# Moving the expert outputs from ScalarE's queue, a bias added in halves, and last sums shared by three engines

## The chip, the cores and the metric

The kernel runs on all 8 cores of one Trainium2 chip, each with its own TensorE (PE), VectorE (DVE), ScalarE (ACT), GpSimd (POOL) and SyncE (SP), its SBUF and PSUM, and 16 DMA engines. The 64 images are split evenly: each core computes 8 of them from start to end, with all weights, and no core waits for another. The metric is the device time of the slowest core in microseconds.

## The reference

A small vision tower works on 196 tokens of 192 dimensions for each image: patches are embedded, then follow a test-time-training attention, a routed feed-forward layer, a causal attention with sinks, and a soft mixture of experts. Each of the five adds to the residual stream `h` or forms it. Only the last is touched here. Cut to what matters, with d = 192, n = 64 experts, p = 16 slots for each and a hidden width of 384:

```python
logits = einsum('bmd,npd->bmnp', x, phi_n)           # x: layer-normed tokens
D = softmax(logits, axis=1)                           # over tokens: dispatch
C = softmax(logits.reshape(bsz, m, n * p), axis=-1)   # over all slots: combine
Xs = einsum('bmd,bmnp->bnpd', x, D)
hdn = layernorm(Xs, ln_g, ln_b)
hdn = gelu(einsum('bnpd,ndh->bnph', hdn, w1) + b1)
Ys = einsum('bnph,nhd->bnpd', hdn, w2) + b2
Y = einsum('bsd,bms->bmd', Ys.reshape(bsz, n * p, d), C)
h = h + Y
```

## The kernel before

The kernel goes through its first four layers and the dispatch of the fifth in stages that pass images through all engines, up to about 568 us. The last stage, `experts_combine_stage`, goes through the experts instead: its 64 experts are taken in 16 steps of GE = 4, and every step serves all 8 images of the core. A step k, between 0 and 15, has these parts.

- SyncE loads `x` (the 4 experts' slots, 384 KB, a row for each slot and image), `w_1` and `w_2` (1,152 KB each, 9,216 bytes in each of 128 partitions). There are 4 buffers of `x` and `w_1` and 3 of `w_2`.
- TensorE transposes `x` (`turn`, L2046 to L2050), VectorE takes the transposes out with gain and shift (`take_xT`), TensorE multiplies by `w_1` (`hidden`, L2066 and L2072), ScalarE applies Gelu (L2162), TensorE multiplies by `w_2` (`output`, L2095, two halves), VectorE copies the results to `y` (`take_y`, L2197) and says so with the semaphore `y_done`.
- `move_y(k)` (L2004) carries `y` to `y_tile` by four DMAs of 96 KB, one for each expert, in rows of 768 bytes. In `y` a partition is a slot of an expert together with an image; in `y_tile` it is a slot, with the images side by side, so that the slots can be contracted over. Two steps fill one tile of 128 slots, so there are ST = 8 tiles; 4 buffers hold them.
- GpSimd adds the bias `b_2` to a filled tile for all 8 images in one instruction (L2036) and counts it in `y_ready`. For the eighth tile VectorE does it, in four parts (`add_last_bias`, L2225).
- The mixing (L2104) multiplies the combine weights of an image by the tile. Six tiles are mixed in three rounds of two tiles and 8 images: a `mix_round` is one image in one round, and two of them are placed into every step from step 5 on. The order is written out by hand. TensorE runs `turn(k + 1)`, `hidden(k)`, a mix, the first half of `output(k - 1)`, a mix, the second half. Round 0 begins in step 5, round 1 in step 9, round 2 in step 13, each at the second place of its step (in step 5 nothing stands at the first place). Round r needs tiles 2r and 2r + 1, and so `y` of step 4r + 3, whose output is finished just before step 4r + 5 begins. Tiles 6 and 7 are mixed at the end.
- `result(n)` ends the work on an image on VectorE: the last partial sum is added from PSUM (L2232), the reciprocal of the denominator is taken (L2234), and for each half t of the tokens acc * rden + H is formed (L2237). SyncE then stores the image (L2026).

SyncE's program is one list. For each k it waits for `xT_psum`, loads `x(k)`, waits for `hid_psum`, loads `w_1(k)`, waits for `out_psum` up to the output of step k - 4, loads `w_2(k - 1)`, and calls `move_y(k - 4)`:

```python
sp.wait_ge(out_psum, uses_to_output(k - W1_BUFS))
weights.load_w_2(sp, k - 1)
move_y(k - W1_BUFS)
```

ScalarE before Gelu of step k waits for the output of step k - 2, since it writes into the same buffer of `hid`. Apart from three small loads at the very start, no DMA is issued from ScalarE.

Of the kernel before, what the change touches and what calls it, by code (L numbers as in the profile page):

```python
# [8 lines left out]
ALU = mybir.AluOpType  # L9
ACT = mybir.ActivationFunctionType  # L10
# [7 lines left out]
IMAGES = ALL_IMAGES // CORES  # L18
# [3 lines left out]
TT = 2  # L22
TP = TOKENS // TT
D = 192
# [23 lines left out]
class Stage:  # L48
# [7 lines left out]
    def sem(self, name):  # L56
        return self.nc.alloc_semaphore(f"{self.name}_{name}")
# [931 lines left out]
ST = SLOTS // 128  # L989
# [883 lines left out]
GE = 4  # L1873
STEPS_E = SOFT_EXPERTS // GE
# [48 lines left out]
def experts_combine_stage(nc, a, H, ident, mix_weights, slots_dram, weights, out):  # L1923
# [4 lines left out]
    with ExitStack() as ctx:  # L1928
# [38 lines left out]
        last_mixed = sem("last_mixed")  # L1967
        acc_full = sem("acc_full")
        rden_done = sem("rden_done")
        res_done = sem("res_done")  # L1970
        out_stored = sem("stored")

        XT_A, XT_B, HIDS, OUTS = 0, 1, 2, (6, 7)
# [10 lines left out]
        def uses_to_output(k):  # L1984

            return 2 * (k + 1) + max(0, 2 * (min(k + 1, STEPS_E - 1) - FIRST_MIX) + 1)
# [3 lines left out]
        @block.sync  # L1990
        def _(sp):
            def load_x(k):

                weights.load_x(sp, slots_dram, k, x[k % W1_BUFS], x_in[k % W1_BUFS])

            def move_y(k):

                tile, first = k // 2, k % 2 * GE * PER_EXPERT
                sp.wait_ge(y_done, k + 1)
                if tile >= Y_BUFS:  # L2000
                    sp.wait_ge(mixed, (tile - Y_BUFS) // 2 + 1)
                for e in range(GE):
                    lo = first + e * PER_EXPERT
                    sp.dma_start(y_tile[tile % Y_BUFS][lo:lo + PER_EXPERT, :, 0:D], y[k % 2][:, e]).then_inc(moved[k % 2], 16)  # L2004

            for k in range(EARLY_BUFS, W1_BUFS):
                load_x(k)
            for k in range(EARLY_BUFS, W1_BUFS):
                weights.load_w_1(sp, k)
                if k < W2_BUFS:  # L2010
                    weights.load_w_2(sp, k)
            sp.dma_start(b_2[:], a["soft_b2"]).then_inc(bias_in, 16)
            for k in range(W1_BUFS, STEPS_E + 1):
                if k < STEPS_E:
                    sp.wait_ge(xT_psum, k - W1_BUFS + 1)
                    load_x(k)
                    sp.wait_ge(hid_psum, (k - W1_BUFS + 1) * 2)
                    weights.load_w_1(sp, k)
                sp.wait_ge(out_psum, uses_to_output(k - W1_BUFS))
                weights.load_w_2(sp, k - 1)  # L2020
                move_y(k - W1_BUFS)
            for k in range(STEPS_E + 1 - W1_BUFS, STEPS_E):
                move_y(k)
            for n in range(IMAGES):
                sp.wait_ge(res_done, n + 1)
                sp.dma_start(out[n].rearrange("(t p) d -> p t d", t=TT), acc[:, n, :, 0:D]).then_inc(out_stored, 16)  # L2026
            sp.wait_ge(out_stored, 16 * IMAGES)

        @block.gpsimd
        def _(pool):  # L2030
            pool.wait_ge(bias_in, 16)
            for tile in range(ST - 1):
                for b in two:
                    pool.wait_ge(moved[b], (tile + 1) * 16 * GE)
                slots = y_tile[tile % Y_BUFS][:, :, 0:D]
                nc.gpsimd.tensor_tensor(slots, slots, b_2[:, tile].unsqueeze(1).to_broadcast([128, IMAGES, D]), ALU.add).then_inc(y_ready, 1)  # L2036

        @block.tensor
        def _(pe):
# [69 lines left out]
            def mix_round(at):  # L2109

                r, n = MIXES[at]
                pe.wait_ge(y_ready, ROUNDS[r][-1] + 1)
                mix(n, out_bank(), ROUNDS[r], True, True).then_inc(out_psum, 1)

            def mix_last(n):

                if n == 0:
                    pe.wait_ge(y_ready, ST - 1)
                if n >= OUTS[0]:
                    pe.wait_ge(out_taken, USES)  # L2120
                mix(n, n, (ST - 2,), True, False)
# [28 lines left out]

        @block.scalar
        def _(act):
            act.wait_ge(vectors_in, 16)
            for k in range(STEPS_E):

                if k >= 2:
                    act.wait_ge(out_psum, uses_to_output(k - 2))
                for e in range(GE):
                    if e % 2 == 0:
                        act.wait_ge(hid_psum, 2 * k + e // 2 + 1)  # L2160
                    for m in range(HC):
                        ins = nc.scalar.activation(hid[k % 2][:, m, e], ps[0:128, HIDS + e, m * ROWS:(m + 1) * ROWS], ACT.Gelu,  # L2162
                                                   bias=b_1[:, k * GE + e, m:m + 1])
                    ins.then_inc(hid_done, 1)

        @block.vector
        def _(dve):
# [59 lines left out]
            def result(n):  # L2227
# [5 lines left out]
                dve.wait_ge(acc_full, n + 1)  # L2233
                nc.vector.reciprocal(rden[:, n], acc[:, n, :, D]).then_inc(rden_done, 1)  # L2234
                dve.wait_ge(rden_done, n + 1)
                for t in range(TT):
                    ins = nc.vector.scalar_tensor_tensor(acc[:, n, t, 0:D], acc[:, n, t, 0:D], rden[:, n, t:t + 1],  # L2237
                                                         H[:, n, t * D:(t + 1) * D], ALU.mult, ALU.add)
                ins.then_inc(res_done, 1)

            dve.wait_ge(vectors_in, 16)
            take_xT(0)
# [160 lines left out]
```

## Time and profile before

| | us |
|---|---|
| median of 3 runs (808.53 to 812.6) | 810.55 |
| the profiled execution, its own time | 809.38 |
| span of its slowest core, core 6 | 807.6 |
| spans of the other cores | 799.5 to 805.0 |

| engine | busy us | share of the span |
|---|---|---|
| PE | 709.6 | 88% |
| PE's weight loads | 634.2 | 79% |
| DVE | 486.5 | 60% |
| ACT | 318.8 | 39% |
| POOL | 162.3 | 20% |

The 40 slices of the page, each 20.2 us long, show the last stage from about the 28th on:

```
PE   4588999999989899999999999978499499799795
DVE  4446665676666488888889898877333034233227
POOL 3353364434520001111110111111001101101110
PEclk9777999999999999999999999998599699899898
DMA  9100000000000600001001000001789789699322
```

A digit is the busy share of a slice in tenths, and PEclk is the clock granted to TensorE in tenths of full speed. Times within rows count from the span's start. The time of the profiled execution is 1.8 us more than its span and 1.2 us less than the median.

### The profile page before, as it was taken

The numbers are of one execution on the slowest core, as the hardware profiler recorded it, in microseconds if no ns is written. First come the engines' busy times: TensorE is split into PE (matmuls) and PEld (weight loads), VectorE is DVE, ScalarE is ACT, GpSimd is POOL, SyncE is SP. The second block draws the span as 40 slices with busy tenths as digits, with TensorE's granted clock in tenths as the row PEclk, the third lists the DMA queues.
The fourth block names the chain that finished last, engine by engine and source line by source line (L and its number), as shares of the span: only waits on it lengthen the run. The fifth ranks groups of instructions, "written<-read, shape, count | busy, mean of one in ns | idle before, by whom it ended". The sixth has DMA issues, their size and how long they took to land.

```text
span 807.6 us, 13612 instructions; the slowest of 8 cores (799.5 to 807.6 us)
## 1 busy us (share of the span) xinstructions
PE 709.6 (88%) x5160; PEld 634.2 (79%) x5160; DVE 486.5 (60%) x1636; ACT 318.8 (39%) x868; POOL 162.3 (20%) x126
## 2 busy tenths in 40 slices
PE   4588999999989899999999999978499499799795
PEld 3366789888878687979788888867499399699795
DVE  4446665676666488888889898877333034233227
ACT  1132333343314465758485666653143122133110
POOL 3353364434520001111110111111001101101110
PEclk9777999999999999999999999998599699899898
DMA  9100000000000600001001000001789789699322
GB/s 209 39 11 1 11 11 0 11 1 1 1 1 5 241 2 2 40 1 41 40 1 41 1 40 2 40 2 59 230 258 311 217 224 269 169 250 261 79 51 70
DMA packets 28475, 65.51 MB, mean 81 GB/s; under 512 B 2641, under 2 KB 22903, under 8 KB 24024
## 3 DMA queue, kind: packets, MB, share of 16 engines
q1 hardware_dynamic: 28042, 64.49, 28.2%
q8 instruction: 41, 0.67, 0.3%
q10 hardware_dynamic: 368, 0.15, 0.1%
q14 instruction: 24, 0.20, 0.1%
HBM read 50.84 MB, written 7.50 MB: 72 GB/s over the span
## 4 chain that ended last, share of the span: by engine, by line
PE 58%; DVE 24%; POOL 6%; DMA 5%; issue 3%; ACT 1%; SPq 1%; DVEq 0%; POOLq 0%; ACTq 0%
PE exp_psum L2095 7%; PE token_psum L1399 6%; PE exp_psum L2104 5%; PE token_psum L1332 5%; PE exp_psum L2066 5%; PE token_psum L425 4%; DMA exp_y_tile<-exp_y 4%; PE token_psum L1441 3%; PE token_psum L524 3%; PE token_psum L510 3%; PE exp_psum L2072 2%; PE token_psum L91 2%; DVE ad_slot_in L1763 2%; PE token_psum L1344 2%; DVE mix_weights L1803 2%
## 5 line engine op out<-in xcount | busy, mean ns | idle before, releaser
L2162 ACT ACTIVATE exp_hid<-exp_psum,expw_vectors 128x128 f32<-128x128 f32 x192 | 51.3, 398 | 138.8 <-PE exp_psum L2072 138.8
L2104 PE MATMUL exp_psum<-exp_y_tile,mix_weights 128*98 128x193 f32 x256 | 50.5, 350 | 22.3 <-POOL exp_y_tile L2036 22.3
L1540 ACT ACTIVATE ad_weights<-token_psum,ad_npk 98x98 f32<-98x98 f32 x192 | 59.8, 392 | 16.4 <-DVE ad_npk L1689 16.3
L2104 PEld LDWEIGHTS exp_psum<-exp_y_tile,mix_weights 128*98 128x98 f32 x256 | 43.5, 176 | 25.0 <-POOL exp_y_tile L2036 23.2
L1332 PE MATMUL token_psum<-ad_kT,ad_qT 96*98 96x196 f32 (+1 forms) x384 | 63.1, 299 | 0.0
L2036 POOL TENSOR_TENSOR exp_y_tile<-exp_y_tile,exp_b 128x1536 f32<-128x1536 f32 x7 | 22.2, 3165 | 190.3 <-DMA exp_y_tile<-exp_y 190.3
L1246 POOL TENSOR_TENSOR ad_s_rstd<-ad_s_veps,ad_mhalf 128x2 f32<-128x2 f32 x32 | 22.3, 696 | 178.7 <-DVE ad_s_veps L1755 178.7
L2197 DVE COPY exp_y<-exp_psum 128x384 f32<-128x384 f32 x32 | 17.8, 558 | 62.9 <-PE exp_psum L2095 62.9
L1399 PE MATMUL token_psum<-ad_d_xnT,ad_phi 96*128 96x196 f32 x256 | 51.1, 346 | 0.6 <-ACT ad_d_xnT L1565 0.6
L510 PE MATMUL token_psum<-tm_m_xnT,tm_moe 97*96 97x196 f32 (+1 forms) x256 | 51.4, 352 | 0.0
L1441 PE MATMUL token_psum<-ad_d_xn,ad_d_weights 98*128 98x193 f32 x256 | 50.6, 336 | 0.0
L524 PE MATMUL token_psum<-tm_moe,tm_hidT 97*98 97x192 f32 (+1 forms) x256 | 47.4, 327 | 3.1 <-DVE tm_acc L864 2.1
L2095 PE MATMUL exp_psum<-expw_w,exp_hid 128*128 128x192 f32 x264 | 47.9, 335 | 0.0
L524 PEld LDWEIGHTS token_psum<-tm_moe,tm_hidT 97*98 97x98 f32 (+1 forms) x256 | 41.2, 165 | 6.4 <-issue 6.4
L1399 PEld LDWEIGHTS token_psum<-ad_d_xnT,ad_phi 96*128 96x128 f32 x256 | 44.1, 199 | 1.9 <-ACT ad_d_xnT L1565 1.9
L2095 PEld LDWEIGHTS exp_psum<-expw_w,exp_hid 128*128 128x128 f32 x264 | 45.1, 197 | 0.6
L510 PEld LDWEIGHTS token_psum<-tm_m_xnT,tm_moe 97*96 97x96 f32 (+1 forms) x256 | 43.6, 175 | 1.9
L315 POOL TENSOR_TENSOR tm_zrstd<-tm_zvar,tm_mhalf 98x24 f32<-98x24 f32 x8 | 33.3, 4162 | 57.2 <-DVE tm_zvar L733 57.2
L425 PE MATMUL token_psum<-tm_w_in,tm_xnT 96*98 96x384 f32 (+3 forms) x128 | 42.9, 489 | 2.1 <-DVEq L932 2.1
L1441 PEld LDWEIGHTS token_psum<-ad_d_xn,ad_d_weights 98*128 98x128 f32 x256 | 42.0, 192 | 1.8 <-issue 1.0
L1332 PEld LDWEIGHTS token_psum<-ad_kT,ad_qT 96*98 96x98 f32 x384 | 41.5, 166 | 1.7 <-ACT ad_weightsT L1549 0.2
L2214 DVE TENSOR_TENSOR exp_acc<-exp_acc,exp_psum 98x386 f32<-98x386 f32 x16 | 8.9, 557 | 47.1 <-PE exp_psum L2104 47.1
(250 smaller groups left out, 1576.3 us busy)
## 6 DMA issues: line engine op xcount, KB each, us to landing
expw_w<-in_soft_w SPq DMA_DIRECT2D x19, 1152.0 KB, 10.4
exp_w<-in_soft_w SPq DMA_DIRECT2D x13, 1152.0 KB, 11.0
exp_y_tile<-exp_y SPq DMA_DIRECT2D x64, 96.0 KB, 7.3
slots<-ad_slot_in SPq DMA_DIRECT2D x7, 768.0 KB, 3.2
expw_x<-slots SPq DMA_DIRECT2D x8, 384.0 KB, 8.0
exp_x<-slots SPq DMA_DIRECT2D x8, 384.0 KB, 8.6
tm_xp<-in_patches SPq DMA_DIRECT2D x8, 196.0 KB, 2.5
out<-exp_acc SPq DMA_DIRECT2D x8, 147.0 KB
```

The costliest lines, as they stand in the source:

```text
L315: nc.gpsimd.tensor_tensor(out[:], x[:], mhalf[:, 0:x.shape[1]], ALU.pow).then_inc(done, 1)
L425: mm = nc.tensor.matmul(o, xnT[f.b][0:K, c, t * TP:(t + 1) * TP], w_in[0:K, c, lo:hi], start=c == 0, stop=c == 1)
L510: mm = nc.tensor.matmul(HB[e % 2][0:DP, o * TOKENS:(o + 1) * TOKENS], w_1[0:K, c, e, o * DP:(o + 1) * DP], m_xnT[0:K, c], start=c == 0, st ...
L524: mm = nc.tensor.matmul(YB[0:TP, t * D:(t + 1) * D], hidT[e % 2][0:K, c, t * TP:(t + 1) * TP], w_2[0:K, c, e], start=c == 0, stop=c == 1)
L1332: nc.tensor.matmul(o, qT[:, g, j, t * TP:(t + 1) * TP], kT[:, g, 0:(t + 1) * TP], start=t == 0, stop=True, skip_group_check=True)
L1399: mm = nc.tensor.matmul(ps[0:128, cols_bank(n, q), s * TOKENS:(s + 1) * TOKENS], phi[:, c, (2 * q + s) * 128:(2 * q + s + 1) * 128], d_xnT ...
L1441: mm = nc.tensor.matmul(ps[0:128, sums_bank(n, q), s * (D + 1):(s + 1) * (D + 1)], d_weights[q % 2][:, t, s * 128:(s + 1) * 128], d_xn[n % ...
L1540: ins = nc.scalar.activation(weights[:, j, columns], ps[0:TP, j, columns], ACT.Exp, bias=npk[:, t, h:h + 1])
L2066: nc.tensor.matmul(out_at(m, e), w_1[k % W1_BUFS][:, e, m * 128:(m + 1) * 128], xT_a[k % 2][:, e], start=m == 0, stop=False, skip_group_ch ...
L2095: mm = nc.tensor.matmul(ps[0:ROWS, bank, parity * D:(parity + 1) * D], hid[k % 2][:, m, e], w_2[k % W2_BUFS][:, e, m], start=m == 0, stop= ...
L2104: mm = nc.tensor.matmul(ps[0:TP, bank, t * (D + 1):(t + 1) * (D + 1)], mix_weights[:, n, tile, tokens], y_tile[tile % Y_BUFS][:, n], start ...
L2162: ins = nc.scalar.activation(hid[k % 2][:, m, e], ps[0:128, HIDS + e, m * ROWS:(m + 1) * ROWS], ACT.Gelu, bias=b_1[:, k * GE + e, m:m + 1])
```

## The change

It has three parts. First, `move_y` goes from SyncE's list into ScalarE's: `move_y(k - 2)` is issued ahead of Gelu of step k, the last two after the last Gelu; SyncE keeps the loads and the stores. Second, GpSimd adds the bias of a tile in two halves of 4 images each, and a mix waits only for the half that its image lies in. Third, in `result(n)` VectorE forms the first half of the tokens only; for the second, ScalarE multiplies by the reciprocal and GpSimd adds `H`, and SyncE waits for both.

```diff
@@ block.sync
-            def move_y(k):
-                ...
                 sp.wait_ge(out_psum, uses_to_output(k - W1_BUFS))
                 weights.load_w_2(sp, k - 1)
-                move_y(k - W1_BUFS)
-            for k in range(STEPS_E + 1 - W1_BUFS, STEPS_E):
-                move_y(k)
             for n in range(IMAGES):
-                sp.wait_ge(res_done, n + 1)
+                for t in range(TT):
+                    sp.wait_ge(res_done[t], n + 1)
                 sp.dma_start(out[n].rearrange("(t p) d -> p t d", t=TT), acc[:, n, :, 0:D]).then_inc(out_stored, 16)
@@ block.gpsimd
                 for b in two:
                     pool.wait_ge(moved[b], (tile + 1) * 16 * GE)
-                slots = y_tile[tile % Y_BUFS][:, :, 0:D]
-                nc.gpsimd.tensor_tensor(slots, slots, b_2[:, tile].unsqueeze(1).to_broadcast([128, IMAGES, D]), ALU.add).then_inc(y_ready, 1)
+                for n in (0, IMAGES // 2):
+                    slots = y_tile[tile % Y_BUFS][:, n:n + IMAGES // 2, 0:D]
+                    nc.gpsimd.tensor_tensor(slots, slots, b_2[:, tile].unsqueeze(1).to_broadcast([128, IMAGES // 2, D]),
+                                            ALU.add).then_inc(y_ready, 1)
+            for n in range(IMAGES):
+                pool.wait_ge(scaled, n + 1)
+                nc.gpsimd.tensor_tensor(acc[:, n, 1, 0:D], acc[:, n, 1, 0:D], H[:, n, D:2 * D], ALU.add).then_inc(res_done[1], 1)
@@ mix_round, mix_last
-                pe.wait_ge(y_ready, ROUNDS[r][-1] + 1)
+                pe.wait_ge(y_ready, 2 * ROUNDS[r][-1] + 1 + 2 * n // IMAGES)
...
-                if n == 0:
-                    pe.wait_ge(y_ready, ST - 1)
+                pe.wait_ge(y_ready, 2 * (ST - 2) + 1 + 2 * n // IMAGES)
@@ block.scalar
+            def move_y(k):
+
+                tile, first = k // 2, k % 2 * GE * PER_EXPERT
+                act.wait_ge(y_done, k + 1)
+                if tile >= Y_BUFS:
+                    act.wait_ge(mixed, (tile - Y_BUFS) // 2 + 1)
+                for e in range(GE):
+                    lo = first + e * PER_EXPERT
+                    act.dma_start(y_tile[tile % Y_BUFS][lo:lo + PER_EXPERT, :, 0:D], y[k % 2][:, e]).then_inc(moved[k % 2], 16)
...
                 if k >= 2:
+                    move_y(k - 2)
                     act.wait_ge(out_psum, uses_to_output(k - 2))
...
+            move_y(STEPS_E - 2)
+            move_y(STEPS_E - 1)
+            for n in range(IMAGES):
+                act.wait_ge(rden_done, n + 1)
+                nc.scalar.activation(acc[:, n, 1, 0:D], acc[:, n, 1, 0:D], ACT.Copy, scale=rden[:, n, 1:2]).then_inc(scaled, 1)
@@ result
-                for t in range(TT):
-                    ins = nc.vector.scalar_tensor_tensor(acc[:, n, t, 0:D], acc[:, n, t, 0:D], rden[:, n, t:t + 1],
-                                                         H[:, n, t * D:(t + 1) * D], ALU.mult, ALU.add)
-                ins.then_inc(res_done, 1)
+                nc.vector.scalar_tensor_tensor(acc[:, n, 0, 0:D], acc[:, n, 0, 0:D], rden[:, n, 0:1], H[:, n, 0:D],
+                                               ALU.mult, ALU.add).then_inc(res_done[0], 1)
```

## Rows read from the trace of the kernel before

**Rows 1.** Waits of PE, 555 to 808 us: us in total, times, longest.

```profile
PE exp_psum L2104 <- POOL exp_y_tile L2036: 22.3, 3, 12.1
```

**Rows 2.** Chain that ended last, 622 to 646 us: start us, us, what.

```profile
625.47 13.39 DMA exp_y_tile<-exp_y
...
639.00 3.17 POOL exp_y_tile L2036
```

**Rows 3.** The same chain, 683 to 757 us, the second and third wait.

```profile
685.92 7.51 DMA exp_y_tile<-exp_y
...
740.29 7.68 DMA exp_y_tile<-exp_y
```

**Rows 4.** Timeline of PE: start us, us, what, [idle before it].

```profile
613.54 0.60 PE L2046 MATMUL exp_psum<-ident,expw_x 128*128 128x128 f32 x4
...
622.73 0.60 PE L2046 MATMUL exp_psum<-ident,exp_x 128*128 128x128 f32 x4
...
656.14 1.47 PE L2104 MATMUL exp_psum<-exp_y_tile,mix_weights 128*98 128x193 f32 x8
...
659.40 0.60 PE L2046 MATMUL exp_psum<-ident,expw_x 128*128 128x128 f32 x4
...
671.18 0.60 PE L2046 MATMUL exp_psum<-ident,expw_x 128*128 128x128 f32 x4
...
696.78 2.89 PE L2104 MATMUL exp_psum<-exp_y_tile,mix_weights 128*98 128x193 f32 x8 [5.14 <-POOL exp_y_tile L2036]
...
702.22 0.60 PE L2046 MATMUL exp_psum<-ident,exp_x 128*128 128x128 f32 x4
```

**Rows 5.** Busy time by stretch: us, PE, PEld, DVE, ACT, POOL, PEclk, DMA share, GB/s.

```profile
624.00:630.00 6.00, 6.00 (x58) 5.59 (x57) 1.81 (x6) 2.58 (x11) 0.00 (x0) 1.00 1.06 298
...
696.00:702.00 6.00, 5.22 (x19) 4.98 (x20) 0.56 (x1) 0.00 (x0) 0.73 (x1) 0.58 0.04 12
```

**Rows 6.** Line 2004, all 64 moves of y.

```profile
DMA to landing us min/median/max: 3.0/7.3/13.4
```

**Rows 7.** Timeline of ACT and SP: one issue, and Gelu of step 5.

```profile
617.57 3.36 SPq L1903 DMA_DIRECT2D exp_w<-in_soft_w  x1
...
627.42 3.20 ACT L2162 ACTIVATE exp_hid<-exp_psum,expw_vectors 128x128 f32<-128x128 f32 x12 [5.99 <-PE exp_psum L2072]
```

**Rows 8.** Timeline of SP: four moves and the next issue after them.

```profile
738.39 2.50 SPq L2004 DMA_DIRECT2D exp_y_tile<-exp_y  x4
756.98 0.33 SPq L1907 DMA_DIRECT2D expw_w<-in_soft_w  x1
```

**Rows 9.** Timeline of ACT at the kernel's start, a load from ACT's queue.

```profile
1.81 0.43 ACTq L683 DMA_DIRECT2D tm_gamma_row<-in_ttt_gamma  x1
```

**Rows 10.** DMA queues, 5.2 to 10.2 us: packets, MB, share of 16 engines.

```profile
q1 hardware_dynamic: 359, 1.17, 88.1%
q10 hardware_dynamic: 111, 0.08, 6.9%
```

**Rows 11.** DMA, 555 to 808 us: packets and sizes.

```profile
DMA packets 24114, 48.65 MB, mean 192 GB/s; under 512 B 1920, under 2 KB 20384, under 8 KB 20512
```

**Rows 12.** Line 1913 alone, the load of x at 616.9 us.

```profile
DMA to landing us min/median/max: 12.3/12.3/12.3
```

**Rows 13.** Groups of instructions on ACT and POOL: count, busy us, mean ns, idle before.

```profile
L1517 ACT COPY ad_v<-token_psum 98x192 f32<-98x192 f32 x16 | 4.3, 323 | 0.0
...
L337 POOL TENSOR_TENSOR tm_g<-tm_xh,tm_gamma 98x192 f32<-98x192 f32 x16 | 9.5, 613 | 3.2 <-DVE tm_xh L758 3.2
L343 POOL TENSOR_TENSOR tm_gx<-tm_g,tm_xh 98x384 f32<-98x384 f32 x8 | 7.9, 993 | 9.3 <-DVE tm_g L774 9.3
```

**Rows 14.** Timeline of DVE, the end of the last two images.

```profile
802.67 0.17 DVE L2234 RECIPROCAL exp_rden<-exp_acc 98x2 f32<-98x2 f32 x1
802.87 0.75 DVE L2237 SCALAR_TENSOR_TENSOR exp_acc<-exp_acc,exp_rden,h 98x192 f32<-98x192 f32 x2
...
804.12 0.17 DVE L2234 RECIPROCAL exp_rden<-exp_acc 98x2 f32<-98x2 f32 x1
```

More of the change, by code:

```diff
@@ L1969, in experts_combine_stage @@
         rden_done = sem("rden_done")
-        res_done = sem("res_done")
+        scaled = sem("scaled")
+        res_done = [sem("res_done0"), sem("res_done1")]
         out_stored = sem("stored")
@@ L1994, in load_x @@
                 weights.load_x(sp, slots_dram, k, x[k % W1_BUFS], x_in[k % W1_BUFS])
-            def move_y(k):
[L1998 to L2004, printed above, removed]
             for k in range(EARLY_BUFS, W1_BUFS):
```

## The prediction

> **What bounds the kernel now.** The change lies in the last stage, so I read the waits of TensorE there first. It waits three times for GpSimd's bias add ahead of a mix, 22.3 us in all, the longest 12.1 [rows 1]. The chain of waits then shows what the first of the three is made of [rows 2]: the last of four moves is issued at 625.47 and lands 13.39 us later, at 638.9; GpSimd adds for 3.17 us, and the mix begins at 642.2, where TensorE had been free since 630.1. The second and third wait have the same shape, with landings of 7.51 and 7.68 us [rows 3] and 5.1 us of idle time each. Each also costs clock: from the mix to the next step TensorE needs 5.44 us after a wait (696.78 to 702.22) and 3.26 without one (656.14 to 659.40) [rows 4]. The granted clock is 0.58 in that stretch, that is mostly 1.2 GHz where it is 2.4 otherwise [rows 5]. So each wait costs 2.2 us more than its length.
>
> The chain is a DMA, and the question is what the moves wait for. Alone, a move lands after 3.0 us; the median is 7.3 and the maximum 13.4 [rows 6]. The difference is what stands ahead of it on SyncE's queue: w_2, issued just before it, and older loads. The 16 DMA engines are full here, with a share of 1.06 and 298 GB/s [rows 5]. A step moves 2304 + 384 + 384 = 3072 KB, or 3.15 MB, which at that rate takes 10.6 us. TensorE needs 9.2 us for a step without mixes (613.54 to 622.73) and 11.8 with two (659.40 to 671.18) [rows 4]. Over the first steps the transfers therefore fall behind, and in later ones they just keep up. The wait of 12.1 us is where they catch up.
>
> Call t0 the moment at which TensorE ends the output of step 4r + 3 and begins the next step: 622.7, 683.0 and 737.6 for the three rounds (0.84 ahead of the first issue). It is at the first mix of the round at t0 + 7.4, + 8.7 and + 8.7. The last move lands at t0 + 16.1, + 10.5 and + 10.4.
>
> **Part 1, the moves on ScalarE's queue.** SyncE loses 64 issues, 2.5 us for the four of a step [rows 8], so x and w_1 are issued some 2.5 us earlier. By itself that gains nothing, since nobody waits for them and the DMA engines are full. ScalarE gets the 64 issues and their two waits. What is queued behind them is Gelu: it begins 4.7 us after t0 (627.42) and takes 3.2 [rows 7]. With y ready at t0 + 0.84 the four issues end at t0 + 3.4, before Gelu could begin, so they cost nothing. Were that cover gone, the next to wait for Gelu is `hidden` of the next step, at t0 + 9.2 + 0.9 for the first expert and 2 us later for the fourth; Gelu may be some 4 us late before TensorE waits. The wait for `mixed` is over before t0, since the last mix of the round it names stands ahead of that output, in step 9 or 13.
>
> What matters is how the landing changes. The trace has no move on a second queue in this stage, so I bound it. The best is a move that is alone: t0 + 6. The worst is that it lands as now, or up to 2 us later, as it now shares with loads issued behind it. The nearest rows are at the start of the kernel. ScalarE issues there a load of 73.5 KB in rows of 768 bytes at 1.81 us [rows 9] while SyncE's queue is full of large rows. Between 5.2 and 10.2 us ScalarE's queue 10 is still sending it, 111 packets with 0.08 MB, beside 359 with 1.17 MB on queue 1 [rows 10]. It has 24% of the packets but 6% of the bytes, and it is spread over five us though nothing is ahead of it on its own queue. I read this as queues that take turns by packets. And a packet is a row: 28 weight loads have 3584 rows of 9,216 bytes, beside 3602 packets over 8 KB in the stage; 16 loads of x and 64 moves make 16,384 rows of 768 bytes, most of the 18,464 between 512 B and 2 KB [rows 11].
>
> On each DMA engine a step has 8 packets of w_1, 8 of w_2, 32 of x and 32 of y. If queues take turns packet by packet, y is through when 32 packets of SyncE's queue are through. Whether these are large or small decides.
> - Round 0. At t0 x of step 7 (32 small packets) is near the head; it is issued at 616.9 and lands 12.3 us later, at 629.2 [rows 12], with w_1 and w_2 behind it. y shares with x instead of standing behind the weights: 629.2 plus y's own time, 384 KB or 1.3 us at 298 GB/s, with the receipt some 2, gives 631.2 to 632, at t0 + 9. Weights that earlier moves have pushed back may now stand ahead; for that I add 1, an estimate. Landing at 632.7, with 0.15 for the semaphore and 1.7 for half an add, the mix begins at 634.6 instead of 642.2: a wait of 4.5 instead of 12.1.
> - Round 1. At t0 w_2 is at the head, then x. y passes with 8 packets of w_2 and 24 of x, where it now passes behind the 8 alone: about 1 us later than now. Besides, the 7.6 us that the shorter first wait no longer lets through are carried along. At 1.2 (11.8 - 10.6) in each of four steps 2.8 are left, of which I charge 1 to y. It lands 2 us later, at t0 + 12.5, the half add ends 1.5 us sooner after it: a wait of 5.6 instead of 5.1.
> - Round 2. Behind w_2 no further load is issued until 756.98 [rows 8], as x and w_1 have run out. y lands as now, and the half add gives 3.6 instead of 5.1.
>
> Sum: 13.7 us of waiting instead of 22.3, a gain of 8.6, of which the halves carry 4.4. The clock losses stay in the sum: waits of 3.6 to 5.6 us are nearest to those of 5.1, which had one each.
>
> By the Trainium skill (DMA: Bandwidth & Descriptors, "Issuing engines are not separate DMA queues") DMAs started from several engines run on the same 16 DMA engines and interleave, and only the sequencer's issue time is saved. That speaks against a gain from this part; by it the sum would keep only the halves and the end of the kernel. The same page ("Queues, rings and completion order") has each engine take turns between queues at packet granularity, with 9 to 17 descriptors in a typical packet; by that, small rows would get several in a turn, and y would land earlier than I say. The start of this trace (6% of the bytes for queue 10) agrees with turns, and rather with one row in each.
>
> **Part 2, the halves.** A whole add takes 3.17 us [rows 2]. From 192 to 384 elements the same operation goes from 613 to 993 ns [rows 13], 1.98 ns for each element and 0.23 us besides, so 768 elements would take 1.75; half of 3.17 is 1.59. I take 1.7, so the first mix is released 1.47 us earlier, 4.4 in three rounds. The second half ends no later than 0.3 us after the whole did, and its first reader comes four mixes later, two steps on. Tile 6 is ready long before its use.
>
> **Part 3, the last sums.** The chain that ends the kernel is VectorE's, with a period of 1.45 us for each image (802.67 to 804.12): add, reciprocal, and two sums of 0.42 us that begin 0.34 apart, 0.75 together [rows 14]. One sum goes away, which leaves a period of 1.11; TensorE's last mixes need 0.65 an image and are ahead. Over 7 periods that is 2.4 us. For the last image ScalarE and GpSimd now come behind the reciprocal: from 804.29 - 2.4 = 801.9 on, 0.05 + 0.32 + 0.05 + 0.61 by the nearest rows [rows 13], so SyncE issues at 803.0 where it now does at 805.1: a gain of 2.1. It is 1.5 if the two take 0.55 and 0.99, and 2.7 if they are hidden. Both stay under the period.
>
> **Sum.** 8.6 + 2.1 = 10.7. Against the profiled execution, 809.38 with a span of 807.6, that gives 798.7. The median of the runs is 1.2 higher, so I forecast 799.9.
>
> **The rivals.**
> 1. *The landing doesn't change.* The DMA engines are full, and work that has to be done is only reordered. Then the halves give 4.4 and the end 2.1: 802.9, or 804.1 on the scale of the median. For it speaks the share over 1.0 [rows 5]; against it that the weights have slack and y has none, so that reordering is just what would help. It is what the first of the rules above would make of it.
> 2. *y gets half the bytes, or better.* Its 384 KB then need some 2 us more than alone and land at t0 + 8; the half add ends at t0 + 9.9, and the waits are 2.5, 1.2 and 1.2. That is 17.4, with clock losses gone at most 4.4 (two of 2.2), and 2.1 at the end: 785.5, or 786.7. If y lands as if alone, all three waits and their clock go: 22.3 + 6.6 + 2.1 = 31.0, or 779.6. Against both speaks queue 10 at the start [rows 10]; in favour, that those rows came from HBM, and these stay in SBUF. The second of the rules above, several small rows in a turn, points here.
> 3. *ScalarE's issues become the bound (slower).* An issue takes 0.6 us with room in the queue, but one took 3.36 when loads were far behind [rows 7]. If the queue of y fills as SyncE's did, Gelu stands behind four such issues. The point from which it decides is 8 us for the four: 2.5, 1.3 of free time and the 4 of Gelu's slack. At 3.36 each, 13.4 us, a step is 5.4 longer; over the four steps in which the transfers fall behind 21.6 us are added and 10.7 gained: 820.3, or 821.5. Against it: each engine's queue of y gets only 32 packets a step, SyncE's had 80.
>
> **How the numbers follow.** The forecast has 0.47, rival 1 0.18, rival 2 0.24, rival 3 0.06; 0.05 is left for losses that cancel the gain, such as an x pushed back by the moves until TensorE waits for it. The range is 785 to 805.5: it takes in the forecast with its bounds (a landing of t0 + 8 to t0 + 15 in round 0 alone gives 797.9 to 804.9), rival 1 and the nearer half of rival 2; its far end and rival 3 are left out. A measurement of this kernel can tell about 0.5%, 4 us, from no change. All cases but rival 3 and the cancelling ones are faster by more; as rival 1 has only 6.4 us, I move a little: faster 0.86, same 0.07, slower 0.07.
>
> **What would show it.** TensorE's waits for L2036 should be three, of 4.5, 5.6 and 3.6 us. The last move of step 3 should land about 7 us after its issue; under rival 1 it is 12 or more, under rival 2 5 or less in all three rounds. Loads of w_1 should land later after their issue than now. Gelu should begin 4.7 us after a step does; if later, rival 3. VectorE's last period should be 1.11 us. The forecast would be wrong most of all if small rows from SBUF do not take turns with large ones from HBM as the two kinds did at the start, or if an x that is pushed back becomes a fourth wait.

## The result, and the profile after

The changed kernel takes 807.24 us in the median of its runs, beside 810.0 for the kernel before. The ratio is 0.9956 (0.9943 to 0.997), a gain of some 3.6 us where 10.7 were forecast. The time lies outside the range of 785 to 805.5. Some executions of any of these kernels are slow ones, with a lower clock on the cores of one die: the ratios compare the others alone, and for e5 and e11 below, whose profiled execution was a slow one, the undisturbed die alone gives the same waits.

The profiled execution took 807.8 us with a span of 806.0. The page of the kernel after (core 1, its slowest; issues with KB each and median us to landing):

```profile
span 806.0 us, 13637 instructions; the slowest of 8 cores (796.4 to 806.0 us)
...
PE 709.4 (88%) x5160; PEld 634.2 (79%) x5160; DVE 484.1 (60%) x1628; ACT 323.0 (40%) x876; POOL 167.7 (21%) x141
...
q1 hardware_dynamic: 18826, 58.19, 24.2%
q10 hardware_dynamic: 9584, 6.45, 3.6%
...
L2026 POOL TENSOR_TENSOR exp_y_tile<-exp_y_tile,exp_b 128x768 f32<-128x768 f32 x14 | 23.1, 1675 | 189.6 <-DMA exp_y_tile<-exp_y 189.6
...
exp_y_tile<-exp_y ACTq DMA_DIRECT2D x64, 96.0 KB, 8.7
```

The change does what it says: y travels on queue 10, and GpSimd adds in 14 halves. But the median move lands after 8.7 us, later than the 7.3 of [rows 6]. TensorE's waits from 555 to 808 us, as the answer to [rows 1]:

```profile
PE exp_psum L2098 <- POOL exp_y_tile L2026: 24.0, 3, 10.5
```

Still three waits. Their sum is no smaller than the 22.3 of [rows 1]. It scatters from core to core (18.1 to 24.0), so I compare medians over the eight cores, of the sum and of each wait: 21.1 us before (each 10.9, 5.6, 4.7), 20.4 after (10.1, 7.4, 2.8). The second wait grew. The chain that ended last (start us, us, what) has the first and the second wait in it, as [rows 2] and [rows 3] did:

```profile
625.13 13.02 DMA exp_y_tile<-exp_y
...
638.28 1.68 POOL exp_y_tile L2026
...
683.80 11.71 DMA exp_y_tile<-exp_y
...
695.65 1.68 POOL exp_y_tile L2026
...
697.37 2.89 PE exp_psum L2098 x8
```

The add takes 1.68 instead of 3.17 us, but the landing in front of it takes 13.02 (13.39 before) in the first round, and in the second 11.71 instead of 7.51. In t0 of the prediction, the last y lands, as the median of the cores, at t0 + 14.9, + 10.9 and + 10.0 before, and + 15.6, + 14.2 and + 9.6 after. So the first and third round stayed, the second got 3.3 us later, and the halves paid for it. The timelines of SP and of ACT at the start of the second round (t0 = 680.24) show what is new:

```profile
680.43 0.33 SPq L1907 DMA_DIRECT2D expw_w<-in_soft_w  x1
680.80 0.43 SPq L1913 DMA_DIRECT2D expw_x<-slots  x1
681.28 0.50 SPq L1903 DMA_DIRECT2D expw_w<-in_soft_w  x1
```

```profile
681.09 3.42 ACTq L2154 DMA_DIRECT2D exp_y_tile<-exp_y  x4
...
684.93 3.21 ACT L2166 ACTIVATE exp_hid<-exp_psum,expw_vectors 128x128 f32<-128x128 f32 x12 [8.57 <-PE exp_psum L2066]
```

The timeline of SP at the same place in the kernel before (t0 = 683.0):

```profile
683.15 0.33 SPq L1907 DMA_DIRECT2D expw_w<-in_soft_w  x1
683.80 2.75 SPq L2004 DMA_DIRECT2D exp_y_tile<-exp_y  x4
686.60 0.62 SPq L1913 DMA_DIRECT2D expw_x<-slots  x1
687.26 0.68 SPq L1903 DMA_DIRECT2D expw_w<-in_soft_w  x1
```

The order was w_2, y, x, w_1. Now x goes out ahead of y, and w_1 ahead of three of its four moves. What that does is seen in the DMA queues of the same core, three steps earlier, where the order is the same: w_2 was issued at 645.10, x at 645.47, w_1 at 646.07, and y from 645.76 to 649.12. The stretches 645.7 to 648.3, 648.3 to 650.4 and 650.4 to 652.4 us (queue, packets, MB, share):

```profile
q1 hardware_dynamic: 47, 0.43, 66.5%
...
q1 hardware_dynamic: 78, 0.68, 103.4%
...
q1 hardware_dynamic: 420, 0.40, 72.4%
q10 hardware_dynamic: 146, 0.10, 16.8%
```

Until 650.4, 4.6 us after the first move was issued, queue 10 has sent nothing, though by then four moves had been issued. The 125 packets of queue 1 in that time hold 1.11 MB, about the bytes of w_2. Then x and y go side by side. Not all of the 4.6 us is w_2's doing. In the last steps of this kernel, where no load is in flight, the first packet of queue 10 comes 1.1 to 1.2 us after the first move's issue (by the packets in the trace). In the 35 steps, over the eight cores, in which queue 10 was empty when the moves were issued behind w_2, it comes after 3.8 to 6.4 us. So w_2 holds y back by 2.5 us or more, and y does not take turns with it. It takes turns with what is issued about when it is.

### The profile page after: what moved, and what is told of

Its sections match the earlier page's. It is cut to its first block, busy times and chain, and to the rows that moved or that the text cites. A ratio compares the mean times of both kernels' runs of the same rounds, so it can differ in the third digit from the quotient of the medians.

```text
span 806.0 us, 13637 instructions; the slowest of 8 cores (796.4 to 806.0 us)
## 1 busy us (share of the span) xinstructions
PE 709.4 (88%) x5160; PEld 634.2 (79%) x5160; DVE 484.1 (60%) x1628; ACT 323.0 (40%) x876; POOL 167.7 (21%) x141
## 4 chain that ended last, share of the span: by engine, by line
PE 59%; DVE 23%; POOL 6%; DMA 6%; issue 3%; ACT 1%; ACTq 1%; SPq 0%; POOLq 0%; DVEq 0%
PE exp_psum L2089 7%; PE token_psum L1399 6%; PE exp_psum L2098 5%; PE token_psum L1332 5%; PE exp_psum L2060 5%; PE token_psum L425 4%; DMA exp_y_tile<-exp_y 4%; PE token_psum L1441 3%; PE token_psum L524 3%; PE token_psum L510 3%; PE exp_psum L2066 2%; PE token_psum L91 2%; DVE ad_slot_in L1763 2%; PE token_psum L1344 2%; DVE mix_weights L1803 2%
## 5 line engine op out<-in xcount | busy, mean ns | idle before, releaser
L1540 ACT ACTIVATE ad_weights<-token_psum,ad_npk 98x98 f32<-98x98 f32 x192 | 59.9, 393 | 16.3 <-DVE ad_npk L1689 16.2
L2026 POOL TENSOR_TENSOR exp_y_tile<-exp_y_tile,exp_b 128x768 f32<-128x768 f32 x14 | 23.1, 1675 | 189.6 <-DMA exp_y_tile<-exp_y 189.6
L1246 POOL TENSOR_TENSOR ad_s_rstd<-ad_s_veps,ad_mhalf 128x2 f32<-128x2 f32 x32 | 22.3, 696 | 178.7 <-DVE ad_s_veps L1755 178.7
## 6 DMA issues: line engine op xcount, KB each, us to landing
expw_w<-in_soft_w SPq DMA_DIRECT2D x19, 1152.0 KB, 10.6
```

What stands on the lines that cost most here:

```text
L1540: ins = nc.scalar.activation(weights[:, j, columns], ps[0:TP, j, columns], ACT.Exp, bias=npk[:, t, h:h + 1])
```

## The experiments

The theory of part 1 that I formed on this: the time at which y's transfer starts is set by the order of issue over both queues, and by leaving SyncE's list the moves let x and w_1 past. The queue as such does nothing. Its rivals are that the second queue itself costs (or gains) something, and that the transfers are bound by bytes, so that no order helps. The ratio of each is to the kernel before. "Waits" below are medians over the eight cores, and so is each sum.

### The three parts alone

Part 1 alone: `move_y` moved as in the change, whole adds, old end.

```
# SyncE
-                move_y(k - W1_BUFS)
# ScalarE, ahead of Gelu of step k
+                    move_y(k - 2)
```

> Part 1 alone: the moves of y are issued from ScalarE's queue, bias add and last sums as before. Theory A (from the trace of the changed kernel): packets of a second queue don't pass the weights that are already with the DMA engines, and since SyncE now issues x and w_1 ahead of the moves, they also share with those. The landing gets no earlier in round 0 and later in round 1; the kernel is then 2 to 4 us slower than before (ratio 1.003 to 1.005), and the waits of TensorE for the bias add are some 27 us in all. Theory B: the part is neutral (ratio 0.999 to 1.001) and the halves or the last sums gave less than was worked out. The prediction on record had this part at 4 us faster.

Measured: ratio 1.0038 (1.0019 to 1.0057), slower by 3 us. The waits are 10.4, 8.3 and 4.2 us, in sum 23.6 instead of 21.1 (I had expected some 27), and these 2.5 us are most of the loss. The part costs time, as theory A has it.

Part 2 alone, from SyncE's queue:

```
+                for n in (0, IMAGES // 2):
+                    slots = y_tile[tile % Y_BUFS][:, n:n + IMAGES // 2, 0:D]
```

> Part 2 alone: the bias add in two halves, moves on SyncE's queue as before. Theory A: every one of the three waits is 1.5 us shorter, 4.4 us in all, ratio 0.9945. Theory B (the halves gave less than worked out): under 2 us.

Measured: 0.9925 (0.9896 to 0.9954), waits 9.6, 3.8 and 3.3, in sum 17.0: 4.1 us less waiting, about 4.4 as the prediction has it.

Part 3 alone:

```
+                act.wait_ge(rden_done, n + 1)
+                nc.scalar.activation(acc[:, n, 1, 0:D], acc[:, n, 1, 0:D], ACT.Copy, scale=rden[:, n, 1:2]).then_inc(scaled, 1)
```

> Part 3 alone: the last sums shared by three engines. Theory A: VectorE's period falls from 1.45 to 1.1 us an image, and the end comes about 2 us earlier, ratio 0.9975. Theory B (this gave less than worked out): under 1 us, and the trace shows VectorE or GpSimd held up by the other.

Measured: 0.9977 (0.9957 to 0.9996), 1.9 us. Beside the 2.1 of the prediction that is right. The three ratios multiply to 0.994; the change measured 0.9956. The parts add up to within the intervals, and the one that was to bring a good 4 us costs 3.

### The order on one queue

The kernel before, with the two calls in SyncE's list exchanged:

```
                 sp.wait_ge(out_psum, uses_to_output(k - W1_BUFS))
-                weights.load_w_2(sp, k - 1)
                 move_y(k - W1_BUFS)
+                weights.load_w_2(sp, k - 1)
```

> The kernel before with one line moved: SyncE issues the four moves of y ahead of w_2 and not behind it, all on one queue. If what delays y is what stands ahead of it in the order of issue (theory A), y lands some 3 to 4 us earlier in every round, the waits of 22.3 us fall to about 12, and the kernel takes about 10 us less (ratio 0.988). If the DMA engines are so full that order is worth nothing (the first rival of the prediction), the landing and the time stay.

Measured: 0.9802 (0.9771 to 0.9832), 16 us from one exchanged line where I had expected 10. The waits of TensorE on its slowest core:

```profile
PE exp_psum L2104 <- POOL exp_y_tile L2036: 11.4, 3, 7.9
```

The last y lands at t0 + 12.7, + 6.7 and + 6.4. In the second and third round that is nearly the "alone" of the prediction (t0 + 6). The bytes of a step are the same, so the rival by which no order helps falls. The waits sink by 10.3 us, in the median from 21.1 to 10.8. Besides, the second and the third are short now (1.4 and 1.1), and their loss of clock, 2.2 us each in the prediction, goes too, which makes 14.7. The first mix after the third wait runs at full speed, 1.55 us where it took 2.89 in [rows 4]:

```profile
738.84 1.55 PE L2104 MATMUL exp_psum<-exp_y_tile,mix_weights 128*98 128x193 f32 x8 [1.48 <-POOL exp_y_tile L2036]
```

Of the 16 steps in this kernel (two on each core) that hold the second or the third wait, 14 are longer than an ordinary step (11.78) and the wait together by 0.2 us, and two by 0.7 and 0.95. In the kernel before it is 1.7 to 3.1.

### The same orders on two queues

Parts 2 and 3 with the moves back behind w_2 on SyncE's queue, the base for the next comparison:

```
                 weights.load_w_2(sp, k - 1)
+                move_y(k - W1_BUFS)
```

> Parts 2 and 3 of the change, with the moves of y left on SyncE's queue behind w_2. If part 1 costs what it costs alone (ratio 1.0038) and the parts add up, this is 0.990, some 4 us faster than the changed kernel. Rival: the parts don't add up, and this one is level with the changed kernel at 0.9956.

Measured: 0.9919 (0.9891 to 0.9947), waits 17.1 in sum. Better than the whole change by the 3 us that part 1 costs.

Now the changed kernel, where SyncE waits after w_2 until ScalarE has issued the moves:

```
# SyncE
                 weights.load_w_2(sp, k - 1)
+                sp.wait_ge(y_issued, k - W1_BUFS + 1)
# ScalarE, at the end of move_y
+                act.sem_inc(y_issued, 1)
```

> The changed kernel, with SyncE waiting before it loads x and w_1 until ScalarE has issued the four moves of the step. The order of issue is that of before (w_2, y, x, w_1), on two queues. If the later landing in round 1 comes from x and w_1 being issued ahead of y (theory A), y lands at t0 + 10.5 to 11 in round 1 again and the time is that of parts 2 and 3 with SyncE's moves, ratio 0.990. If the queue of its own is what costs (theory C: a second queue gets less than its turn), y lands at t0 + 13 or later also here and the ratio stays 0.995 or above.

Measured: 0.9914 (0.9889 to 0.9939), waits 10.7, 3.4 and 2.8, in sum 16.9. The two queues with the old order take the time that one queue takes. SP's timeline on core 1, at the second round, then ACT's:

```profile
674.06 0.33 SPq L1907 DMA_DIRECT2D expw_w<-in_soft_w  x1
677.51 0.38 SPq L1913 DMA_DIRECT2D expw_x<-slots  x1
677.93 0.66 SPq L1903 DMA_DIRECT2D expw_w<-in_soft_w  x1
```

```profile
674.72 2.72 ACTq L2156 DMA_DIRECT2D exp_y_tile<-exp_y  x4
```

w_2, y, x, w_1, as before the change. These four moves land, and in the kernel after those of the second round (minimum, median, maximum from issue to landing, one answer for each kernel: this one, then after):

```profile
DMA to landing us min/median/max: 6.2/6.4/7.1
```

```profile
DMA to landing us min/median/max: 8.2/10.5/11.7
```

Over the cores the last y of the second round lands at t0 + 10.2 instead of + 14.2, all of the loss of part 1 and a little more.

The other order on two queues, SyncE's wait ahead of w_2:

```
+                sp.wait_ge(y_issued, k - W1_BUFS + 1)
                 weights.load_w_2(sp, k - 1)
```

> The changed kernel, with SyncE waiting until ScalarE has issued the four moves before it loads w_2, x and w_1. The order of issue is that of y ahead of w_2 on one queue, but on two queues. If only the order of issue counts (theory A), this is level with the moves ahead of w_2 on SyncE's queue with parts 2 and 3: ratio 0.974, y landing at t0 + 6.5 in rounds 1 and 2, one wait of some 6 us in round 0. If a second queue costs something by itself, it is slower than that by over 0.3%.

Measured: 0.9755 (0.9713 to 0.9798). Each core has one wait of size left, 8.4 us in the median, where I had expected some 6; the last y of the first round lands at t0 + 13.9, in the second and third at + 6.9 and + 6.1. On core 7 SyncE issues w_2 at 683.30, behind the four moves (680.60 to 683.19), and these land as if alone, 3.1 to 3.5 us after issue, where 3.0 is the minimum of [rows 6]:

```profile
680.60 2.59 ACTq L2156 DMA_DIRECT2D exp_y_tile<-exp_y  x4
```

```profile
DMA to landing us min/median/max: 3.1/3.4/3.5
```

The packets show the start too. In the second round queue 10 sends its first packet 1.1 to 1.4 us after the first move's issue here, and 4.0 to 4.7 us after it in e6, over the eight cores. The two kernels differ only in whether w_2 is issued behind the moves or ahead of them.

Between the two, only w_1 held back, so that w_2 and x stand ahead of y:

```
                     load_x(k)
+                    if k > W1_BUFS:
+                        sp.wait_ge(y_issued, k - W1_BUFS)
                     sp.wait_ge(hid_psum, (k - W1_BUFS + 1) * 2)
                     weights.load_w_1(sp, k)
```

> The changed kernel, with SyncE waiting for the issue of the four moves ahead of w_1 only; w_2 and x are still issued ahead of them. It splits the later landing in round 1 (t0 + 14.2 against 10.2 when both are held back) between x and w_1. By bytes x, 384 KB, is worth 1.3 us and w_1 the rest, up to what goes by turns: y at t0 + 11.5, ratio 0.992 to 0.993. If x alone delays y as much, t0 + 13 or later and 0.995.

Measured: 0.997 (0.9927 to 1.0012), waits 19.6. The last y of the second round lands at t0 + 13.7, and this is where I missed: by bytes an x of 384 KB ahead should cost 1.3 us over the + 10.2 of e6, and it costs 3.5. w_1, three times as large, adds at most the last 0.5 to + 14.2, which is less than the cores differ (+ 12.4 to + 15.3 in the kernel after). On one core a move of that round lands 10.5 us after issue at most:

```profile
DMA to landing us min/median/max: 7.5/8.2/10.5
```

So it is mostly x that delays y. x comes in as many small rows as y does (32 on each DMA engine, where a weight load has 8), so a count of packets fits better than one of bytes. No run here changed the rows of x, so that reading is not shown. Nor is it shown what the weights behind x take from y once x is through.

### Another issuing engine

The changed kernel with the moves on GpSimd, ahead of its adds:

```
             for tile in range(ST - 1):
+                move_y(2 * tile)
+                move_y(2 * tile + 1)
                 for b in two:
```

> The changed kernel, with the moves issued from GpSimd's queue instead of ScalarE's. The order of issue against SyncE's loads is the same. Theory D: the two queues of SyncE and ScalarE have a common stage behind them that takes transfers in the order of issue, so that y can't start while w_2 and x are being handed out; GpSimd's transfers don't pass through it, their packets take turns with w_2 from about 2 us after issue, and y lands earlier than with ScalarE's queue, at t0 + 11 or less in round 1. Theory E: it is the DMA engines themselves; the first packets of y start, as with ScalarE's queue, about when w_2 is through, and y lands at t0 + 14 in round 1.

Measured: 0.9976 (0.9951 to 1.0001), waits 10.6, 4.5 and 3.5, in sum 19.6. In the first and third round the landings are those of ScalarE's queue (+ 16.1, + 10.2). In the second five of the cores have them at about t0 + 11 and three at + 14.5. The kernel on GpSimd, the four issues of a step in POOL's timeline, and its queue from 560 to 800 us (packets, MB, share):

```profile
648.10 2.09 POOL L2028 DMA_DIRECT2D exp_y_tile<-exp_y  x4 [5.81 <-DVEq L2211]
```

```profile
q0 software_dynamic: 3072, 6.30, 12.7%
```

SyncE's own queue, with the old order, is still the better one (e5, by 0.6%). The trace decides between the theories D and E. On core 3 w_2 is issued at 647.49 and the first move at 648.41. From 648.4 to 652.0 us, 3.6 us after that issue, only SyncE's queue has sent anything, again about the bytes of w_2 (packets, MB, share):

```profile
q1 hardware_dynamic: 132, 1.13, 93.9%
```

GpSimd's moves do not pass w_2 either, so a stage that only the queues of SyncE and ScalarE share is not what holds y back. That is theory E, as far as the start goes; its t0 + 14 came on three cores. Why five cores escape the delay of the second round stays open.

### The best order, and what is left of the wait

The exchange of e4 with parts 2 and 3:

```
                 sp.wait_ge(out_psum, uses_to_output(k - W1_BUFS))
+                move_y(k - W1_BUFS)
                 weights.load_w_2(sp, k - 1)
```

> The moves of y on SyncE's queue ahead of w_2, with parts 2 and 3. The waits of the version with the order alone are some 8.1, 1.5 and 1.5 us; half an add takes 1.5 off each. 0.9802 less 0.0055 for the halves and 0.0023 for the last sums gives 0.972 if they add up, with clock losses gone in rounds 1 and 2 a little less. Rival: once y is early, TensorE meets x or w_2, which now land later, and the ratio stays at 0.98.

Measured: 0.9739 (0.971 to 0.9767), 21 us faster than before and 18 faster than the change. Its time agrees with that of e9 (0.9755) within the intervals, as e5's does with that of e6, so a second queue by itself is worth no more than these can tell, some 3 to 4 us. The first round is not quite the same: with the moves on ScalarE's queue the last y lands at + 16.2 in e6 and + 13.9 in e9, on SyncE's at + 14.0 in e5 and + 11.8 in e7. The same landing scatters from + 13.2 to + 15.1 between kernels with one order on SyncE's queue (before, e2, e3), so whether that is the queue stays open. The wait on the slowest core:

```profile
PE exp_psum L2112 <- POOL exp_y_tile L2039: 10.0, 2, 9.1
```

One wait of size is left, that of the first round (median 6.2), with its landing at t0 + 11.8. Loads issued in earlier steps stand in front of it. I tried to get y ahead of the w_1 of its own turn too:

```
-                    sp.wait_ge(hid_psum, (k - W1_BUFS + 1) * 2)
-                    weights.load_w_1(sp, k)
                 sp.wait_ge(out_psum, uses_to_output(k - W1_BUFS))
                 move_y(k - W1_BUFS)
+                if k < STEPS_E:
+                    sp.wait_ge(hid_psum, (k - W1_BUFS + 1) * 2)
+                    weights.load_w_1(sp, k)
                 weights.load_w_2(sp, k - 1)
```

> The moves ahead of both weight loads on SyncE's queue, with parts 2 and 3: w_1 is issued after the moves of the step too, and so some 5 us later than with the moves ahead of w_2 only. Theory: in round 0 the moves then wait for x of step 7 and what is left of two weight loads instead of three, the wait of 6.2 us falls to 3 or less, ratio 0.970. Rival: the transfers of the first steps are so far behind that w_1, issued later, becomes a wait of its own and the ratio is 0.974 or above.

Measured: 0.9717 (0.9664 to 0.977), a wait of 6.8 where I had expected 3 or less. The timelines suggest why. On core 0 the first w_1 of this list is issued at 597.43; in e7 it was at 579.70. Its 1.2 MB then no longer use the time before the first move: from 590 to 597 us the share of the DMA engines is 0.08 here and 0.60 in e7. What the moves no longer have ahead of them in the list, the later start of the loads gives back (read on one core, not tested). Last, e7 again, but the loads of w_1 for steps 4 to 7 leave out half of their columns (and the kernel's result is wrong), so that 2.36 MB less is in flight before the first wait:

```
-        sp.dma_start(self.w_1[k % W1_BUFS][:], self.a["soft_w1"][k]).then_inc(self.w_1_in[k % W1_BUFS], 16)
+        blocks = slice(0, W1_BLOCKS // 2) if 4 <= k < 8 else slice(0, W1_BLOCKS)
+        sp.dma_start(self.w_1[k % W1_BUFS][:, blocks], self.a["soft_w1"][k][:, blocks]).then_inc(self.w_1_in[k % W1_BUFS], 16)
```

> The fastest order so far (moves ahead of w_2 on SyncE's queue, parts 2 and 3), where the loads of w_1 for steps 4 to 7 bring only half of their columns, so the results of those steps are left partly wrong. 2.36 MB or some 8 us of transfers less stand ahead of the moves of step 3. If the wait of round 0 is the transfers that are behind after the first steps, it falls from 6.2 us to nothing or nearly so, and the kernel takes some 8 us less with the clock, ratio 0.964. If it is something else about the first round (a buffer, GpSimd), the wait stays.

Measured: 0.9644 (0.9585 to 0.9703). The first wait falls from 6.2 to 1.8 us, the landing from t0 + 11.8 to + 7.3. So this wait is the backlog of the steps without mixes, as the prediction has it: bytes, which neither place in the list that I tried removes.

The time follows from the waits in these kernels, to within 2.1 us. With the waits saved against before (21.1), 2.2 us of clock for each wait that goes or nearly goes (1.8 us or less in the median), and 2.1 for the end where part 3 is in:

| kernel | waits | by the sum, us | measured, us (ratio x 810) |
|---|---|---|---|
| the change | 20.4 | -2.8 | -3.6 |
| e1 | 23.6 | +2.5 | +3.1 |
| e2 | 17.0 | -4.1 | -6.1 |
| e3 | 19.9 | -3.3 | -1.9 |
| e4 | 10.8 | -14.7 | -16.0 |
| e5 | 17.1 | -6.1 | -6.6 |
| e6 | 16.9 | -6.3 | -7.0 |
| e7 | 6.2 | -21.4 | -21.1 |
| e8 | 19.6 | -3.6 | -1.9 |
| e9 | 8.4 | -19.2 | -19.8 |
| e10 | 6.8 | -20.8 | -22.9 |
| e11 | 19.6 | -3.6 | -2.4 |
| e12 | 2.5 | -27.3 | -28.8 |

The model with which the prediction turns waits into time held. The waits that it put in did not.

## Why the prediction was wrong

**What bounds the stage: right.** Three waits for a DMA on full DMA engines. e4 and e7 show that these waits with their clock are worth 15 to 20 us. The window from 696 to 702 us of the kernel after (columns as in [rows 5]) again has the low clock:

```profile
696.00:702.00 6.00, 4.63 (x17) 4.39 (x18) 0.56 (x1) 0.00 (x0) 2.95 (x2) 0.56 0.01 3
```

**Part 1: the step that failed.** "If queues take turns packet by packet, y is through when 32 packets of SyncE's queue are through" holds for what is issued at about the same time, not against a load issued before. What had been issued before was served first: queue 10 sent nothing for 4.6 us behind a w_2 that had been issued 0.66 us ahead of it. The rows from the start of the kernel [rows 10], on which I rested it, show two queues side by side, and they don't say what was issued first. SyncE's timeline in the kernel before does:

```profile
1.68 0.42 SPq L62 DMA_DIRECT2D tm_ttt_weights<-in_ttt_weights  x1
```

These weights, 1011 KB, went out 0.13 us ahead of ScalarE's load at 1.81 [rows 9]. So those rows show two loads issued together, and I took them for more than that.
- Round 0. "y shares with x instead of standing behind the weights": it did not pass the weights. Landing t0 + 15.6 where I had + 10, a wait of 10.1 where I had 4.5. This is rival 1, whose sign (12 us or more after issue) shows in the 13.02 of the chain. It takes 5.6 us from the sum.
- Round 1. "Issued some 2.5 us earlier. By itself that gains nothing": true, but it isn't free. x and w_1 now go out at t0 + 0.6 and + 1.0, ahead of most of y's issues, and take its place. I charged 2 us in all, 1 for the shorter first wait and 1 for sharing. The first never came due, as that wait stayed, so the term for sharing is the one that was too small; it is 3.3 (+ 14.2 after, + 10.9 before), and the hold of e6 takes it away. The wait is 7.4 instead of 5.6.
- Round 2. No x or w_1 is left to come past. Landing + 9.6 for + 10.4, a wait of 2.8 for 3.6: right.

The waits were to fall from 22.3 to 13.7 us, by 8.6; they fell from 21.1 to 20.4, by 0.7. These 7.9 us are the difference between 799.9 and 807.24 (7.3), to within what a measurement can tell. In sum part 1 was to gain a good 4 us and costs 3 (e1). Rival 1 had the sign of round 0, but it left the other rounds alone, and its 804.1 is 3 us short. That part 1 alone could make the kernel slower without ScalarE's issues becoming the bound was in none of my cases, save in the 0.05 kept for losses that cancel the gain.

Two rules of the Trainium skill (DMA: Bandwidth & Descriptors) stood beside this step. The first, that DMAs of several engines run on the same 16 DMA engines, so that only issue time is saved, agrees with the times of e5 against e6 and e7 against e9. It is here even the saved issue time that did harm. The second, taking turns between queues at packet granularity, agrees with the stretch from 650.4 us on, and in the stretch before it no turn is seen.

**Part 2: right.** A half takes 1.68 us where I took 1.7, and e2 gives 4.1 us of the 4.4 in waits. Its ratio is worth 6.1 us, with an interval of 3.7 to 8.4 that holds the forecast.

**Part 3: right.** The timelines of DVE, ACT and POOL at the end, the answer to [rows 14]:

```profile
799.87 0.17 DVE L2243 RECIPROCAL exp_rden<-exp_acc 98x2 f32<-98x2 f32 x1
...
800.99 0.17 DVE L2243 RECIPROCAL exp_rden<-exp_acc 98x2 f32<-98x2 f32 x1
```

```profile
802.31 0.46 ACT L2173 ACTIVATE exp_acc<-exp_acc,exp_rden 98x192 f32<-98x192 f32 x1 [0.66 <-DVE exp_rden L2243]
```

```profile
802.84 0.52 POOL L2030 TENSOR_TENSOR exp_acc<-exp_acc,h 98x192 f32<-98x192 f32 x1 [0.53 <-ACT exp_acc L2173]
```

The period is 1.12 us (1.11 forecast), GpSimd's sum 0.52 to 0.59 (0.61), ScalarE's scaling 0.46 (0.32: my row was another copy). e3 gives 1.9 us for 2.1.

**Rival 3: did not come.** The four issues stretch to 3.42 us when loads are behind, but Gelu begins at 684.93, t0 + 4.7, as before. Its cover held. Loads of w_1 do land later after their issue, as forecast: 14.0 us in the median, on the slowest core, instead of 10.9.

**Rival 2: the size was real, the way was not.** With y first, two of the three waits go (e7, e9) or nearly so (e4). A second queue does not bring that about.

## What to carry to other kernels

A transfer on another engine's queue did not pass a large load that was issued 0.7 to 0.9 us before it, neither on ScalarE's queue nor on GpSimd's. Look in the timelines at the order of issue over all queues, and put the transfer that something waits for ahead of the loads that have slack; here exchanging two lines is worth 16 us, and the change of queue costs 3. When an issue leaves a list, what stood behind it moves up: ask who then comes in front of the transfer that was moved. And a wait that comes from a backlog of bytes (the first round here) was shortened by order (10.9 us before, 6.2 in e7), and all but cured only by fewer bytes (e12).

## What the runs showed of the hardware that I had not expected

- A queue with work sent no packet for 4.6 us behind another's load, issued 0.66 us ahead (the stretches of the queues above), where a first packet comes 1.1 to 1.2 us after its issue with no load in flight.
- An x of 384 KB in small rows ahead of y delayed it by 3.5 us (e11 against e6); 1152 KB of w_1 in large rows beside it added 0.5 at most.
- A wait did not always cost clock. In the kernel after, core 5 (its timeline of PE, the third wait) mixes at full speed right after 2.83 us of idle time, and core 2, after 2.68, at half speed:

```profile
749.38 1.55 PE L2098 MATMUL exp_psum<-exp_y_tile,mix_weights 128*98 128x193 f32 x8 [2.83 <-POOL exp_y_tile L2026]
```

```profile
742.82 2.90 PE L2098 MATMUL exp_psum<-exp_y_tile,mix_weights 128*98 128x193 f32 x8 [2.68 <-POOL exp_y_tile L2026]
```

- GpSimd issues the four moves in 2.09 us, a little faster than SyncE's 2.50 [rows 8], and its queue carries them in 3072 packets for 6.30 MB, though the 64 moves are 8192 rows of 768 bytes [rows 11].
